# Transformer layers with attention and a routed expert block: unit 0's loads, the router's parts and the first maxima in another order

**Trace summary.** How to read it: one execution, slowest core, us unless ns; L and a number is a source line. 1 busy time by engine, 2 the same in 40 slices (tenths; PEclk the granted TensorE clock), 3 DMA queues, 4 the chain that set the end, 5 groups by cost and what they waited for, 6 DMA issues and landing times.

```text
span 1416.5 us, 29401 instructions
## 1 busy us (share of the span) xinstructions
PE 1208.2 (85%) x11804; PEld 603.1 (43%) x11804; DVE 981.7 (69%) x2112; ACT 868.0 (61%) x1115; POOL 381.2 (27%) x569
## 2 busy tenths in 40 slices
PE   3688888899888999889989899899989899888874
PEld 2333344445444444444444444444444435344323
DVE  5688677667776677668676777667777687666633
ACT  1035666667666666576667676676666676575652
POOL 4143721222131310322213220323203210133551
PEclk9579999999999999899999999999999999999978
DMA  8201432323341232303423231403423041211110
GB/s 258 82 28 42 155 128 70 119 67 101 88 140 38 79 100 60 118 21 125 118 76 106 63 117 41 140 18 121 122 68 103 26 152 29 67 48 48 39 54 16
DMA packets 108872, 120.14 MB, mean 85 GB/s; under 512 B 12096, under 2 KB 95168, under 8 KB 108736
## 3 DMA queue, kind: packets, MB, share of 16 engines
q1 hardware_dynamic: 100288, 90.38, 20.7%
q0 software_dynamic: 8448, 27.88, 6.6%
HBM read 78.63 MB, written 40.89 MB: 84 GB/s over the span
## 4 chain that ended last, share of the span: by engine, by line
PE 55%; DVE 25%; ACT 8%; issue 5%; DMA 4%; POOL 1%; SPq 1%; POOLq 0%; DVEq 0%; ACTq 0%
DVE mx L1273 17%; PE PS L1034 15%; PE PS L997 11%; PE PS L1016 6%; PE PS L953 4%; ACT PR L822 4%; PE PS L936 3%; PE PS L956 3%; PE PS L940 2%; PE PS L977 2%; PE PS L1003 2%; DVE st L1163 2%; PE PS L1022 1%; PE PS L916 1%; DMA x<-orec 1%
## 5 line engine op out<-in xcount | busy, mean ns | idle before, releaser
L1273 DVE TENSOR_REDUCE mx<-PS 128x1 f32<-128x512 f32 (+3 forms) x1280 | 754.6, 632 | 263.7 <-PE PS L1003 170.4
L822 ACT ACTIVATE PR<-PS 128x1024 f32<-128x1024 f32 (+3 forms) x768 | 596.4, 808 | 320.2 <-PE PS L1022 212.5
L997 PE MATMUL PS<-Kop,Qop 64*128 64x512 bf16 (+3 forms) x1536 | 390.3, 340 | 113.0 <-DVE mx L1273 106.0
L1034 PE MATMUL PS<-PR,vbuf 128*32 128x512 f32 (+3 forms) x3072 | 340.4, 513 | 1.3 <-ACT PR L822 1.3
L1016 PE MATMUL PS<-Qop,Kop 64*128 64x512 bf16 (+3 forms) x1536 | 314.1, 334 | 15.0 <-ACT PR L822 10.0
L997 PEld LDWEIGHTS PS<-Kop,Qop 64*128 64x128 bf16 x1536 | 107.8, 94 | 351.8 <-DVE mx L1273 271.6
L1016 PEld LDWEIGHTS PS<-Qop,Kop 64*128 64x128 bf16 x1536 | 97.5, 94 | 160.7 <-issue 74.6
L1003 PE MATMUL PS<-idb,mk 64*128 64x64 bf16 (+1 forms) x1536 | 165.9, 203 | 0.0
L1022 PE MATMUL PS<-idb,mk 64*128 64x64 bf16 x2048 | 149.3, 193 | 0.0
L1003 PEld LDWEIGHTS PS<-idb,mk 64*128 64x128 bf16 x1536 | 128.1, 97 | 46.7 <-issue 6.1
L621 POOL CAST mp<-negm 128x16 bf16<-128x16 f32 x64 | 15.9, 249 | 489.1 <-DVE negm L1280 489.1
(11 more groups left out here) (103 smaller groups left out, 1110.1 us busy)
## 6 DMA issues: line engine op xcount, KB each, us to landing
Qop<-qst SPq DMA_DIRECT2D x64, 256.0 KB, 2.7
Kop<-kst SPq DMA_DIRECT2D x64, 256.0 KB, 3.1
kst<-parts SPq DMA_DIRECT2D x32, 256.0 KB, 2.7
qst<-parts SPq DMA_DIRECT2D x16, 384.0 KB, 2.6
kst<-parts SPq DMA_DIRECT2D x32, 128.0 KB, 2.4
qst<-parts SPq DMA_DIRECT2D x16, 256.0 KB, 2.7
Qop<-mrow SPq DMA_DIRECT2D x256, 3.0 KB
onum<-osb SPq DMA_DIRECT2D x256, 16.0 KB
```

The lines of the kernel that those rows point to most:

```text
L822: act.activation(PR[:, c % 4, :, 0:n], PS[:, 2 * (c % 2):2 * (c % 2) + 2, 0:n], ACT.Exp)\
L997: last = pe.matmul(PS[:, bank, n * e:n * e + n], Qop[r, par, a, P * i:P * i + P], Kop[r, kb, a, 512 * c:512 * c + n], start=e == 0, stop=n ...
L1034: last = pe.matmul(PS[32 * h:32 * h + 32, 4, q0 - 512 * qh:512], vbuf[:, par, kt, h, :], PR[:, 2 * (t % 2) + h // 2, h % 2, 0:n], start=t ...
L1273: dve.tensor_reduce(mx[:, par, i, 2 * heads[0] + j:2 * heads[-1] + j + 1:2, c], PS[:, bank, 0:n * len(heads)].rearrange("p (h n) -> p h n" ...
```

**Old kernel.**

| what | value |
|---|---|
| time, median of 3 runs | 1408.53 us (1408.29 to 1410.82) |
| the profiled execution | 1418.29 us, span 1416.5 us |
| TensorE (PE) busy | 1208.2 us, 85% |
| VectorE (DVE) busy | 981.7 us, 69% |
| ScalarE (ACT) busy | 868.0 us, 61% |
| GpSimd (POOL) busy | 381.2 us, 27% |
| the logits, 16 tiles on PE (line 1118) | 38.30 to 45.29 us |
| DVE, logits to gates (lines 1350 to 1372) | 45.40 to 50.87 us |
| DVE, unit 0's 40 maxima and the 4 routing pieces | 50.79 to 86.01 us |
| first matmul of the second pass (line 1016) | 84.45 us |
| granted PE clock, 0 to 28 us | 1.00 |
| granted PE clock, 45.2 to 86 us | 0.50 |

**Task.**

```python
# x: (2, 1024, 128); L=4 layers, D=128, H=16 heads of 8, F=512; E=8 experts
def _L0_attn_ref(x, ...):
    for i in range(L):
        xn = layer_norm(x, ln1_w[i], ln1_b[i])
        x = x + mha(xn, mask, in_proj_w[i], ...)      # softmax(q k / sqrt(8) + causal ALiBi mask) v
        xn = layer_norm(x, ln2_w[i], ln2_b[i])
        h = gelu(xn @ ffn1_w[i].T + ffn1_b[i])
        x = x + (h @ ffn2_w[i].T + ffn2_b[i])
    return layer_norm(x, final_w, final_b)

def _L0_ffn_ref(x, ...):
    logits = xf @ router_w + router_b
    top_w, sel = top_k(logits, 2)
    gates = softmax(top_w)
    for i in range(E):                                 # written as a dense loop over experts
        out_i = gelu(xf @ w1[i] + b1[i]) @ w2[i] + b2[i]
        acc = acc + out_i * sum(gates * (sel == i))

x = x + _L0_attn_ref(xn, ...) + _L0_ffn_ref(xn, ...)
```

**Patch.** Unit 0's left-half loads are issued behind the left half's stores and ahead of most of the right half's. The lo part of the first two splits moves from GpSimd to VectorE. The logits are cut in two: tiles 0 to 7 come behind the first two turns, tiles 8 to 15 in pairs behind steps 1, 3, 5 and 7. The first 12 maxima come ahead of the router's work on VectorE, the two rank matmuls come behind step 13 in place of step 8, and the routing pieces stand behind steps 16, 21, 26 and 31 in place of 10, 16, 22 and 28. Up to step 32 the steps go round the four PSUM banks 5, 6, 2 and 3 in place of two.

```diff
--- before.py
+++ after.py
@@ -197,6 +197,13 @@
                                  ("turn0", 0))]
 START_BANK = (7, 5, 7, 5, 7, 5, 7, 5, 7)
 START_AFTER = (0, 0, 2, 2, 3, 4, 5, 6, 8)
+FIRST_BANKS = tuple((5, 6, 2, 3)[k % 4] if k < 32 else 5 + k % 2 for k in range(P1N))
+
+
+def last_use(k):
+    return max((i for i in range(k) if FIRST_BANKS[i] == FIRST_BANKS[k]), default=None)
+
+
 END = [((), k, c) for k, c in
        [("wo", 0), ("ln2", 0)] + [("h", (0, f)) for f in range(FT)] + [("wo", 1), ("y", 0), ("ln2", 1)]
        + [("h", (1, f)) for f in range(FT)] + [("y", 1)]]
@@ -558,12 +565,15 @@
                     outputs(u, U, 1)
 
 
-            for c in range(2):
-                staging(c, 0, c, (0, 1, 2))
-            for half in range(2):
-                sp.wait_ge(c_stg[0][half], STG)
-                for u in range(2):
-                    load(u, u, u, half)
+            staging(0, 0, 0, (0, 1, 2))
+            staging(1, 0, 1, (0,))
+            sp.wait_ge(c_stg[0][0], STG)
+            load(0, 0, 0, 0)
+            staging(1, 0, 1, (1, 2))
+            load(1, 1, 1, 0)
+            sp.wait_ge(c_stg[0][1], STG)
+            for u in range(2):
+                load(u, u, u, 1)
             minus_max(number(START, "turn0", 0), 0, 0)
             phase(0, 0, None, 0, len(START), FIRST_PLAN)
             for l in range(L - 1):
@@ -746,11 +756,9 @@
             for i in range(4):
                 rstd_of(i, i % 2)
             split_mid(0, 0, 0)
-            split_lo(0, 0, 0)
+            split_mid(1, 0, 1)
             for i in range(4, 6):
                 rstd_of(i, i % 2)
-            split_mid(1, 0, 1)
-            split_lo(1, 0, 1)
             pool.wait_ge(S["s_taken"], number(START, "v", 1) + 1)
             values(0, 0)
             pool.wait_ge(S["c_wA"], 48)
@@ -865,12 +873,12 @@
             for c in range(2):
                 n = number(START, "ln1", c)
                 norm_out(n, 1, 0, 0, c, START_BANK[n])
-            for c in range(2):
-                split_hi(c, 0, c, number(START, "k", c) + 1)
-                if c == 1:
-                    for k in range(2):
-                        x0_out(k)
-                split_mid(c, 0, c)
+            split_hi(0, 0, 0, number(START, "k", 0) + 1)
+            split_mid(0, 0, 0)
+            split_hi(1, 0, 1, number(START, "k", 1) + 1)
+            for k in range(2):
+                x0_out(k)
+            split_mid(1, 0, 1)
             for k in range(2, 4):
                 x0_out(k)
             act.wait_ge(S["s_gd"], 1)
@@ -1108,20 +1116,35 @@
                 if kind in ("q", "k", "v"):
                     project(START_AFTER[n], "qkv".index(kind), 0, 0, c, START_BANK[n])
 
-            for k in range(4):
+            def routing_turn(k):
                 pe.wait_ge(S["s_lnxc"], (1, 2, 5, 6)[k])
                 for t in range(4):
                     last = pe.transpose(PS[:, k, P * t:P * t + P], xe[:, 4 * k + t, :], idf[:, :])
                 last.then_inc(S["s_lnT"], 1)
+
+            def logits(first, end):
+                for t in range(first, end):
+                    last = pe.matmul(PS[:, 4, E * t:E * t + E], x0[:, P * t:P * t + P], rw[:, :], start=True, stop=True)
+                if end == NT:
+                    last.then_inc(S["s_lgp"], 1)
+
+            routing_turn(0)
+            routing_turn(1)
+            pe.wait_ge(S["s_lnev"], 2)
+            logits(0, NT // 2)
+            routing_turn(2)
+            routing_turn(3)
+
+            pe.wait_ge(S["s_taken"], 8)
             pe.wait_ge(S["s_lnev"], 4)
-            for t in range(NT):
-                last = pe.matmul(PS[:, 4, E * t:E * t + E], x0[:, P * t:P * t + P], rw[:, :], start=True, stop=True)
-            last.then_inc(S["s_lgp"], 1)
-
-            pe.wait_ge(S["s_taken"], 8)
             for k in range(P1N):
-                p1_step(0, 0, 0, 0, k, first=True)
-                if k == 8:
+                earlier = last_use(k)
+                if earlier is not None:
+                    pe.wait_ge(S["s_p1m"], earlier + 1)
+                p1_step(0, 0, 0, 0, k, first=True, where=(FIRST_BANKS[k], -3))
+                if k in (1, 3, 5, 7):
+                    logits(NT // 2 + k - 1, NT // 2 + k + 1)
+                if k == 13:
                     pe.wait_ge(S["s_g"], 3)
                     pe.matmul(PS[:, 0, 0:E * RANKS], tri[:, :], eq[:, :, :].rearrange("p e k -> p (e k)"), start=True, stop=True)
                     pe.matmul(PS[:, 1, 0:E * RANKS], ones[:, 0:P], eq[:, :, :].rearrange("p e k -> p (e k)"),
@@ -1340,11 +1363,22 @@
             for n, (_, kind, c) in enumerate(START):
                 out_of_bank(n, kind, c, 0, 0, 0, 0, START_BANK[n])
 
+            def split_lo(m, row, c):
+                cols = slice(512 * c, 512 * c + 512)
+                dve.wait_ge(S["s_mid"], m + 1)
+                dve.tensor_tensor(parts[:, 2, :, cols], x32[:, row, :, cols], parts[:, 1, :, cols],
+                                  ALU.subtract).then_inc(S["s_lo"], 1)
+
+            split_lo(0, 0, 0)
             for c in range(2):
                 ln_stats(4 + c, 1, c, xin)
+            split_lo(1, 0, 1)
             for c in range(2):
                 ln_apply(4 + c, 1, c, xin, xe)
 
+            dve.wait_ge(S["s_ms"], 3)
+            for k in range(P1L):
+                maximum(0, 0, k, FIRST_BANKS[k])
             dve.wait_ge(S["c_const"], 16 * 13)
             dve.wait_ge(S["s_lgp"], 1)
             dve.tensor_tensor(lg[:, :, :], PS[:, 4, 0:NT * E].rearrange("p (t e) -> p t e", e=E),
@@ -1418,11 +1452,10 @@
                     dve.wait_ge(S["s_g"], 23)
                     dve.tensor_scalar(wrow[:, :], home[:, :], place[:, TILES:TILES + 1], None, ALU.add).then_inc(S["s_route"], 1)
 
-            dve.wait_ge(S["s_ms"], 3)
-            for k in range(P1N):
-                maximum(0, 0, k)
-                if k in (10, 16, 22, 28):
-                    routing((k - 10) // 6)
+            for k in range(P1L, P1N):
+                maximum(0, 0, k, FIRST_BANKS[k])
+                if k in (16, 21, 26, 31):
+                    routing((k - 16) // 5)
             phase(0, 0, None, 0, len(START), FIRST_PLAN)
             for l in range(L - 1):
                 phase(2 * l + 1, 1, l, l + 1, odd_base(l), ODD_PLAN)
```

**Predicted.** VectorE was taken to set the end of unit 0's first pass; 2.7 us from 12 maxima in its idle time plus 1.4 us of rank wait made 4.1 us, from 1408.53 to 1404.4 us, range 1401.6 to 1407.2.

**Outcome.** About level: a run takes 0.39% less time than it did.

The changed kernel is faster: 1407.19 us (median of 19 runs, 1403.25 to 1412.48) against 1411.69 us (19 runs, 1408.29 to 1419.56) for the kernel before in the same rounds. The ratio, the median over the rounds of the one time by the other, is 0.9961, 95% interval 0.9947 to 0.9976; of 1411.69 us that is 5.5 us, 3.4 to 7.5 (the two medians lie 4.5 apart). The forecast was 1404.4 us with 1401.6 to 1407.2, so the median lies at the range's upper edge, 0.01 us inside; the kernel before measured 3.2 us more in these rounds than the 1408.53 us from which the forecast started.

What follows compares the result with a forecast made beforehand.

Steps and rivals of the forecast that it cites:

- the forecast's gain of 4.1 us: Start of the second pass: about 4.1 us earlier, from 2.7 us for the maxima and 1.4 us for the rank wait.
- Where the time is bound: Unit 0's first pass: VectorE sets the end, idle 8.96 us until the logits, then nearly without gaps to 85.8.
- 12 maxima into the idle time: VectorE before the logits: 12 maxima costing 7.3 us end near 50, gates near 55.4, 4.6 us later; 2.7 us gained.
- The wait for the rank matmuls: VectorE's 1.96 us wait mostly falls away, as steps 12 and 13 give it work meanwhile: 1.4 us gained.
- the lo parts on VectorE: Two operations, about 1.2 us each, mostly before the turns, delay them some 0.3 us, included in the first step's 38.8.
- The loads: Unit 0's left loads can go at about 34 instead of 39.76, letting TensorE's first step begin near 38.8.
- its way to a slower kernel: Left loads landing only near 45: gates at 61.5, rest at 87.5, 1410.2 us; slower by over 0.2% given 0.05.
- The rest shifts with it: After the first pass: all that follows shifts with the second pass's start, about 4.1 us earlier, to 1404.4 us.

**Why the prediction was right, and where it was not.**

The kernel became faster by 0.39% (0.24% to 0.53%), 5.5 us, because unit 0's first pass, where VectorE sets the end, ended earlier: the second pass began at 78.26 us instead of 84.45, 6.19 us earlier. Two parts of the change make this: of the 6.19 us the new order gives about 3.5 and the four PSUM banks, on top of it, about 2.65. With the four banks put alone into the kernel before, the second pass began 4.42 us earlier; with the changed kernel put back on two banks, so that the new order is left, 2.95 us earlier, or 3.5 without the 0.59 us by which that execution opened late. They overlap: alone, the banks shorten the first 12 maxima from 7.95 to 6.32 us (routing piece and the wait for the rank matmuls taken off), and these are the ones that the order takes out of the way.

The time fell into the forecast's range with some luck: the forecast's gain of 4.1 us on the 1411.69 us of these rounds would have been 1407.6, above its upper edge of 1407.2. The median came in at 1407.19 only because the kernel gained more than was forecast, from a part that the forecast left out.

- **Where the time is bound.** The forecast said that VectorE's work from the logits on sets the end of unit 0's first pass. It held: a shift of its maxima was found again, to a tenth, in the first matmul of the second pass (79.63 against 85.82 for the last maxima reduced, 78.26 against 84.45 for the matmul).
- **12 maxima into the idle time.** Forecast: they end near 50, the router's gates come at 55.4, and 2.7 us are gained. Measured: 50.07 and 55.56. Before, the 12 took 50.79 to 63.34, 12.55 us, of which a routing piece took 2.64 and the wait for the rank matmuls (the two matmuls behind the router's choice) 1.96; the 7.95 us left went, and the gates came 4.77 us later, so 3.2 us were gained. Some 0.8 of it is the banks' as well: on two banks, the same order took 9.56 us from the first maximum to the 12th (41.87 to 51.43), on four 8.79 (41.28 to 50.07).
- **The wait for the rank matmuls.** Forecast 1.4 us less, of 1.96; measured 1.96 to 0.93, 1.03 less.
- **The step that failed: the four banks have no term in the sum.** The forecast took the maxima from the chain by their length, which is the same before and after, and gave the banks neither a term nor a word. But the chain, that is, each operation with what released it, held a TensorE step between two maxima on one bank, some 0.70 us from one 512-column maximum to the next; with four banks they start 0.60 apart. The maxima of steps 12 to 39 took 22.37 us before (63.45 to 85.82) and 24.07 after (55.56 to 79.63); without the routing pieces between them (three of 3.82 us in all before, four of 6.46 after) and the wait for the rank matmuls (0.93, after), that is 18.55 and 16.68, so 1.9 us came from here. The runs bear it out: with the changed kernel put back on two banks the same sum is 18.6 (56.92 to 82.87, less 6.44 and 0.92), with the four banks alone in the kernel before 16.59. 3.2 + 1.0 + 1.9 is 6.1 of the 6.19 us, where the forecast had 4.1; without what the banks gave, the order brought 3.5, a little less than the forecast.
- **The second miss: the lo parts on VectorE.** Forecast: about 0.3 us of delay for the turns (TensorE's transposes for the router), and the first step near 38.8. Measured: 40.58. The two operations, 1.22 us each, do not fall into idle time: they stand in VectorE's queue ahead of the second row's normalisation, which began at 34.53 instead of 32.28, and VectorE's idle time comes behind it. With the lo parts back on GpSimd and the rest of the change kept, the second pass began 1.54 us earlier still, at 76.72. By luck the miss cost the forecast little: the 12 steps, the logits between them and their maxima then took 9.5 us (40.58 to 50.07) where it had reckoned 11.2 (38.8 to 50). It had added the maxima and the logits up, but the maxima ran on VectorE while TensorE was at the logits, and VectorE stood idle for only 2.18 us between the first maximum and the 12th.
- **Why the normalisation stayed as long.** It took 4.15 us, against 4.16 before, though GpSimd's subtraction no longer stood beside it. Eight operations of this shape took 2.36 us at 14.50, where GpSimd ran beside them only an operation on 4 elements per partition. In the kernel before, one of the eight took 2.14 us, beside a GpSimd subtraction of 2.12; in the changed kernel two took 1.31 and 1.30 us, from 35.89 and 37.12 on, beside GpSimd's next work, two bias adds from 35.86 on that took 2.48 together. The Trainium skill ("SBUF — State Buffer", section "Who interferes with whom") says that a VectorE instruction in a two-port mode and a GpSimd instruction shut each other out for a whole instruction, and that `tensor_scalar` can run in such a mode when its operands allow it. The 2.14, 1.31 and 1.30 us agree with that; no run takes GpSimd's adds away.
- **The loads.** The forecast needed them landed by 38.8, and its way to a slower kernel was that they land near 45 (by its own terms the rest would then end at 87.8, not 87.5; nothing hangs on it). They did not stop the first step; but the early issue was no help either: with the loads behind all stores again they went out 1.75 us later, and the second pass began at 78.16. It is the lo parts' move that had brought the last store's issue from 39.3 to 35.2 us. The two parts remedy the same wait: with the lo parts back on GpSimd the last store went out at 39.30, and the first step did wait for a load, the one of `Kop` issued early, at 34.49, and began at 39.05. That the early issue makes the lo parts' move unneeded is seen from this; that it is needed there is not shown by a run.
- **The rest shifts with it.** The start of the second pass moved by 6.19 us and the whole by 5.5 (3.4 to 7.5), so nothing given back later is seen beyond the spread of the runs. What the single traces add or take later is told with the granted clock in the last section.

What remains open is how the 5.5 us split over the parts in whole runs: the ratios of the five kernels lie between 0.9939 and 0.9967 with overlapping intervals, and the four banks alone have 0.9958 (0.9930 to 0.9985) against the whole change's 0.9961. So whole runs do not show that the order adds anything to the banks; the split rests on the traces' first 85 us alone, one trace for each kernel.

**What to carry to other kernels.**

Two buffers between a producer and a consumer are not enough when a refill with its two semaphore steps and the consumer's operation (0.69 and 0.70 us here) together take longer than two of the consumer's operations at their closest (2 x 0.60): read the starts of the consumer's operations, not their lengths, and see whether the chain goes through the producer between them. Before moving an operation to an engine with idle time, look at what stands behind it in that engine's queue; idle time that comes later does not make room for it. And where two edits cure the same wait, take each back alone: one of them may be a cost only, as the lo parts' move was here beside the early loads.

**What the runs showed of the hardware.**

Maxima that find their bank ready start before the record of the one ahead has ended: 0.60 us apart at 0.69 us each. An operation's recorded length is thus no measure of the spacing.

TensorE's granted clock was 0.50, the lower of its two levels, in both kernels from 45.2 to 78 us, and a step's matmul of 512 columns took 0.60 to 0.62 us there. In the kernel before with the four banks alone the clock was 1.00 from 57.5 to 60 us, and the matmul at 57.69 took 0.39. What two banks cost where the clock is high over the whole pass, no run shows.

The traces of the two kernels drift against each other by several us behind the first pass, with no edit there. For the same work, between the fifth and the sixth of GpSimd's casts of the maxima, the changed kernel took 34.73 us (124.28 to 159.01) and the kernel before 33.22 (131.11 to 164.33), at a lower granted clock; between two later ones the changed kernel took 23.53 us (294.34 to 317.87) and the kernel before 24.79 (300.37 to 325.16). The windows over these stretches (window, length, busy time of PE, PEld, DVE, ACT and POOL, granted clock, DMA share, GB/s), of the kernel before and then of the changed one:

```profile
131.00:164.00 33.00, 26.39 (x228) 11.19 (x229) 21.55 (x45) 17.17 (x22) 20.49 (x24) 0.90 0.32 105
...
300.00:325.00 25.00, 23.52 (x212) 10.69 (x210) 18.98 (x42) 15.34 (x20) 5.66 (x8) 0.93 0.28 90
```

```profile
124.00:159.00 35.00, 28.37 (x225) 12.33 (x225) 21.91 (x45) 16.75 (x22) 20.98 (x24) 0.81 0.30 96
...
294.00:318.00 24.00, 22.52 (x217) 10.60 (x217) 19.24 (x43) 15.62 (x20) 5.76 (x9) 1.00 0.29 95
```

The clock was 0.81 against 0.90 in the first and 1.00 against 0.93 in the second, and the slower trace is the one with the lower clock both times. Such stretches stood at different places in these two executions. Over whole runs time and clock go together too: of 35 runs of the kernel before, the fastest, 1406.83 us, had a mean granted clock of 0.956 and the slowest, 1424.09 us, 0.941. So a gain of 6 us stands in runs that spread over 10, and one profile's 11.1 us less span is not the gain.
